# First graph walk: order of TensorE's spreads, turns and sums within a batch

**Profile.** One profiled execution on the slowest core, in us unless ns is written; L12 is line 12 of the kernel. 1 busy time (PEld: TensorE's weight loads), 2 busy tenths in 40 slices (PEclk: granted clock), 3 DMA queues, 4 the chain that ended last, 5 costly groups with the idle time before them and its releaser, 6 DMA issues. The chain is left out here.

```text
span 3768.9 us, 70869 instructions
## 1 busy us (share of the span) xinstructions
PE 2900.2 (77%) x16523; PEld 2209.6 (59%) x16524; DVE 2339.3 (62%) x7664; ACT 1372.4 (36%) x4843; POOL 1858.0 (49%) x1892
## 2 busy tenths in 40 slices
PE   8587878788878888885777766676766766599998
PEld 6466666666666666674555555455554545557666
DVE  6767666777677677785555545456665666435445
ACT  5544444444444444432222222133333421532332
POOL 0465666666656665403655555665555554501111
PEclk9799998999889898997778887777877777599999
DMA  5455666656656665413444653533322333532230
GB/s 191 136 162 159 166 161 164 162 162 165 161 159 163 163 164 159 132 44 89 114 114 118 200 165 82 152 85 84 81 79 79 84 83 85 187 119 71 93 110 12
DMA packets 210444, 476.63 MB, mean 126 GB/s; under 512 B 46797, under 2 KB 96473, under 8 KB 210218
## 3 DMA queue, kind: packets, MB, share of 16 engines
q0 software_dynamic: 119696, 367.15, 35.8%
q1 hardware_dynamic: 76030, 93.51, 7.7%
q10 hardware_dynamic: 14492, 13.40, 1.1%
HBM read 414.65 MB, written 64.16 MB: 127 GB/s over the span
## 5 line engine op out<-in xcount | busy, mean ns | idle before, releaser
L1256 POOL DMA_INDIRECT weights<-table,w_idx x880 | 841.0, 956 | 727.5 <-issue 282.3
L769 POOL DMA_INDIRECT w_G<-table,w_idx x880 | 892.1, 1014 | 611.0 <-issue 277.3
L898 PE MATMUL PS<-w_G,w_S 128*128 128x260 f32 x3520 | 990.2, 429 | 92.6 <-DVE ACC L986 66.7
L898 PEld LDWEIGHTS PS<-w_G,w_S 128*128 128x128 f32 x3520 | 703.3, 211 | 216.9 <-issue 52.5
L1463 PE MATMUL PS<-weights 128*128 128x257 f32 x1760 | 610.0, 486 | 221.8 <-DVE ACC L1660 110.1
L1463 PEld LDWEIGHTS PS<-weights 128*128 128x128 f32 x1760 | 389.6, 243 | 338.6 <-issue 221.9
L986 DVE TENSOR_TENSOR ACC<-ACC,PS 128x520 f32 x464 | 320.5, 691 | 287.1 <-PE PS L898 216.2
L974 DVE TENSOR_TENSOR w_G<-w_G 128x512 f32<-128x512 f32 x660 | 445.2, 702 | 25.8 <-ACT w_G L799 5.9
L810 ACT ACTIVATE w_G<-w_G 128x64 f32<-128x64 f32 x1760 | 444.0, 339 | 0.0
L1660 DVE TENSOR_TENSOR ACC<-ACC,PS 128x257 f32 x464 | 196.3, 423 | 322.0 <-remote 118.2
L1284 ACT ACTIVATE w_PW<-w_Z 128x4 f32<-128x4 f32 x220 | 45.6, 207 | 906.2 <-DVE w_Z L1645 724.9
(11 more groups left out here) (324 smaller groups left out, 3745.8 us busy)
## 6 DMA issues: line engine op xcount, KB each, us to landing
xbuf<-XR SPq DMA_DIRECT2D x8, 2064.0 KB
weights<-in_L_ffn_w SPq DMA_DIRECT2D x16, 1024.0 KB, 8.5
XR<-xbuf SPq DMA_DIRECT2D x7, 2064.0 KB, 8.8
w_G<-table,w_idx POOLq DMA_INDIRECT x880
weights<-table,w_idx POOLq DMA_INDIRECT x880
table<-ACC SPq DMA_DIRECT2D x49, 260.0 KB
table<-row ACTq DMA_DIRECT2D x49, 129.0 KB, 2.2
weights<-table SPq DMA_DIRECT2D x49, 129.0 KB
```

What stands on the lines that cost most here:

```text
L769: pool.indirect_dma_start(G[:, r, b, :], None, table, IndexOn(ap=idx[:, r, b:b + 1], axis=0)).then_inc(fetched[r], 16)
L898: last = pe.matmul(PS[:, 2 * j + a, 0:W // layer.banks], lhsT, rhs, start=b == slots[0], stop=b == slots[-1])
L1256: pool.indirect_dma_start(G[:, r, b, :], None, table, IndexOn(ap=idx[:, r, b:b + 1], axis=0)).then_inc(fetched[r], 16)
```

**Timings so far.**

- median of 3 runs: 3768.58 us (3768.05 to 3772.3)
- profiled execution, its own time: 3770.63 us
- its span in the profile: 3768.9 us
- mean granted TensorE clock, whole span: 0.854
- TensorE busy: 2900.2 us (77%)
- VectorE busy: 2339.3 us (62%)
- GpSimd busy: 1858.0 us (49%)
- ScalarE busy: 1372.4 us (36%)

**Computes.**

```python
h = (x @ W).reshape(n, heads, out_ch)
a_src = jnp.sum(h * att_src[None], axis=-1)
a_dst = jnp.sum(h * att_dst[None], axis=-1)
e = jax.nn.leaky_relu(a_src[src] + a_dst[dst], NEG_SLOPE)
m = jax.ops.segment_max(e, dst, num_segments=n)
p = jnp.exp(e - m[dst])
denom = jax.ops.segment_sum(p, dst, num_segments=n)
alpha = p / denom[dst]
out = jax.ops.segment_sum(h[src] * alpha[..., None], dst, num_segments=n)
```

**Modification.** In the step of TensorE in the first walk, the spread for batch n+2 and the turn for batch n+3 are issued ahead of both sums of batch n. Before, the spread stood between the two sums and the turn behind them.

```diff
             def step(b):
                 n, r = b.n, b.slot(RING)
                 t, mine = tiles_of(pe, b.back(-2)), steps_of(b)
-                for step_ in mine[:len(mine) // 2]:
+                spread_nodes(b.back(-2), t)
+                turn(n + 3, (r + 3) % RING)
+                for step_ in mine:
                     sum_up(n, r, *step_)
-                spread_nodes(b.back(-2), t)
-                for step_ in mine[len(mine) // 2:]:
-                    sum_up(n, r, *step_)
-                turn(n + 3, (r + 3) % RING)
```

**Forecast.** A new spread-to-spread loop, 6.8 us or 7.15 us at clock 0.90, was taken to bound the first walk: 0.5 us a batch over 6.64, 110 us over 217 batches, giving 3,880 us, range 3,730 to 4,120 us.

**Effect.** Run time went up by 4.0%.

| | before | after |
|---|---|---|
| median of 8 runs each | 3771.05 us (3768.05 to 3775.57) | 3922.61 us (3907.98 to 3932.15) |
| ratio after / before | | 1.0397, 95% interval 1.0381 to 1.0414 |
| profiled execution, its own time | 3770.63 us | 3917.38 us |
| its span | 3768.9 us | 3915.7 us |
| mean granted TensorE clock, whole span | 0.854 | 0.848 |

The change made the kernel slower by 151.6 us. The forecast was 3,880 us within 3,730 to 4,120 us.

What follows compares the result with a forecast made beforehand.

Steps and rivals of the forecast that it cites:

- the early spread closes a loop, slower by 0.5 us a batch: First walk: spread-to-spread loop across TensorE, VectorE and ScalarE takes 7.15 us against 6.64, 110 us over 217 batches; slower 0.72.
- the first sum itself: Term of the new loop in the first walk: TensorE's first sum of a batch, put in at 1.97 us.
- The 0.82 us until the signal: Term of the new loop: from the end of the first sum's records at 915.30 to its signal at 916.12.
- a signal that comes only behind the second sum: Worse case in the first walk: first sum's signal comes only after the sum behind it; loop grows by nearly 2 us.
- the wait of the copy for the turn: First walk before: ScalarE's copy idles 3.21 us for turned tiles, closing the loop; the change was to remove this wait.
- the time could end on the other side, at 3,640 us: First sum's signal at once, TensorE at full clock: loop about 6.0 us, 0.6 us a batch saved; chance of faster 0.24.
- no work is added or removed: Beyond the 110 us nothing is added or removed; VectorE's and ScalarE's own work fits within the new loop.

**Why the time rose, and what the prediction had right and wrong.**

**The cause.** The change closes a loop across three engines. TensorE spreads the logits' terms for the next batches only after ScalarE copied a turned tile; ScalarE copies only after it weighed the batch before; the weights wait for VectorE's logits; and these stand behind the merge of the first sum. With the spread issued ahead of both sums, the first sum comes behind the spread, and each batch has to go once around: spread, turn, first sum, merge, logits, weights, copy, next spread. In the changed kernel's timeline one round is 6.78 us; the walk's periods are 7.34 us on average instead of 6.64, and 219 of them make the 152 us by which the walk grew, of 151.6 us in all. Before, a spread, the second sum, a turn and the next first sum stood between the first sum and the next spread, and covered the same links.

Three measurements carry this. Moving the spread alone gave 1.0453 times the time before, moving the turn alone 0.9979. Cutting the loop in the changed kernel, by copying ahead of the weights or by making the logits ahead of the merge, brought its 1.0397 down to 1.0116 and 1.0131. And with the gathers replaced by plain transfers the change still cost 305 us (3,657.29 against 3,352.26 us), with one round seen at 5.90 us where the order of before needed 4.37, at a granted clock of 0.97 and 0.98.

**That the early spread closes a loop, slower by 0.5 us a batch:** right in its mechanism, low in size. The prediction added the links up to 6.8 us, or 7.15 us at the clock's mean of 0.90, and forecast 110 us; measured were 7.34 us and 152 us. Over 215 batches of the changed kernel the links are, on average: 1.17 us from the spread to the first sum, 2.60 for the records of the sum ahead of the merge, 0.91 from their end to the merge, 0.61 to the logits, 1.12 to the weights, 0.14 to the copy and 0.74 to the next spread, 7.29 us together. The undersized term is the first sum itself, for which 1.97 us were put in, or 2.2 at the clock of 0.90. It takes 1.99 us in the 126 batches in which the clock was full all through it, but 3.36 us in 77 in which it was lower (0.58 on average), and in the other 12 two sums stand ahead of the merge and take 4.11. One batch at the low clock follows, with TensorE idle for 5.29 us ahead of it; first the stretch's busy time (PE, PEld, DVE, ACT, POOL, clock, DMA share, GB/s), then its timeline:

```profile
183.59:187.00 3.41, 3.32 (x21) 2.77 (x22) 1.89 (x4) 1.88 (x8) 2.15 (x3) 0.50 0.70 205
```

```profile
183.59 1.06 PE L882 MATMUL PS<-w_parts,w_ST 128*128 x12 [5.29 <-ACT w_ST L793]
...
184.98 6.07 PE L898 MATMUL PS<-w_G,w_S 128*128 128x260 f32 x16
...
188.90 0.70 DVE L984 TENSOR_TENSOR ACC<-ACC,PS 128x520 f32 x1 [3.42 <-PE PS L898]
```

Here the merge starts 3.92 us after the first sum, where the prediction had 2.79 us for the sum and its signal. The 0.82 us until the signal were near the average of 0.91 by luck: they were read off between a sum's end and a copy that in truth waited for an older turn, and single batches differ widely. The batches with a full clock wait 1.36 us for the signal and the slower ones 0.29, so the first take 7.09 us a round and the second 7.47. In the batch at 906.49 us the sum and its signal take 3.10 us, in another, whose first sum starts at 1002.70 us and is merged at 1007.20, 4.5 us. Without gathers they take 2.27 us on average. The prediction named a signal that comes only behind the second sum as the way to a worse time; the merge starts after the second sum's records end in 41 of the 215 batches.

**That the wait of the copy for the turn is what closes the loop before, and that the change takes it away:** this is the step that failed. The wait did go (392.9 us of ScalarE's idle time ahead of the copy became 0.0), but it was a symptom. With the turn moved up alone the wait shrank to 77.4 us, and the kernel took 0.9979 times the time before. What paced the batches before, by their timeline, is a loop through GpSimd: it issues four gathers, TensorE's signals arrive only about a microsecond after these, however old they are, and the next gathers wait for them. One batch of the kernel before (start, length, engine, line, operation, idle time before and its releaser):

```profile
910.34 0.95 POOL L769 DMA_INDIRECT w_G<-table,w_idx  x1 [1.52 <-PE PS L898]
...
911.28 1.99 PE L898 MATMUL PS<-w_G,w_S 128*128 128x260 f32 x8
...
914.10 0.96 POOL L769 DMA_INDIRECT w_G<-table,w_idx  x1 [0.30 <-issue]
...
916.17 0.70 DVE L986 TENSOR_TENSOR ACC<-ACC,PS 128x520 f32 x1 [1.94 <-PE PS L898]
...
916.82 0.94 POOL L769 DMA_INDIRECT w_G<-table,w_idx  x1 [1.77 <-PE PS L898]
```

The merge at 916.17 reads the sum whose records end at 913.27, and VectorE had idled 1.94 us for it. The copy at 916.12 reads a turn whose records end at 913.50, and GpSimd's next gather at 916.82 starts 0.7 us behind the same release. All three are let go at 916.1, 1.06 us after the fourth gather's issue ended at 915.06. The 4.72 us of four gathers, those 1.06 us and 0.7 us to the next gather are the 6.48 us from 910.34 to 916.82, one batch. Over the walk the four gathers take 4.98 us on average and the way from there to the next gather 1.62 us, and the 175 merges for which VectorE waited over 0.3 us started 2.09 us on average after the records of their sum ended. With the gathers replaced by plain transfers from SyncE the order of before fell to 4.64 us a batch on average and the kernel from 3811.39 to 3352.26 us. Where VectorE still waited for a merge, it started 0.15 us after the records. That run takes away both parts, the late signals and GpSimd's own time for the gathers. Of the 459 us at most about 300 are the signals', by the estimate that prompt signals would leave GpSimd 5.28 us a batch.

**That the time could end on the other side, at 3,640 us:** it would have needed the first sum's signal at once. That case was given a round of 6.0 us, and with no gathers the round is 5.98 us on average, so its size was right. Its conditions aren't met while the gathers run: the merge starts 0.91 us after the sum's records on average (0.15 without gathers), and the granted clock during the first sum is 0.84.

**That no work is added or removed:** right. The matmul records are the same in number, and neither VectorE nor ScalarE nor the data (the DMA share fell from 0.60 to 0.54) has more to do. TensorE's clock, which the prediction took at its mean in the kernel before, fell from 0.90 to 0.87 over the walk.

**What stays open.** Both cuts of the loop end 1.2 and 1.3% above the kernel before, with batches of 4.4 to over 10 us in turn. Late signals in long batches are seen, but what they are worth by themselves there wasn't measured. Nor was it measured how many of the 152 us come from TensorE's lower clock and how many from the loop at a full clock; in the batches with a full clock the round is still 7.09 us. Nor was it tried whether GpSimd's writing of the gathers' descriptors or their queue holds the signals back: the plain transfers took away both. The amount of data isn't it, since they moved 228 GB/s beside TensorE's prompt signals, against 161 GB/s in the kernel before.

The Trainium skill, in "DMA: Bandwidth & Descriptors" (SWDGE vs HWDGE vs iDMA), says that GpSimd writes descriptors for its DMAs into rings in SBUF, while those issued from SyncE use no such ring. That fits the difference between the two kinds of run; no run here separates it from the queue itself.

**What to carry to other kernels.**

Before moving an instruction up on one engine, follow what it produces through the other engines' program orders back to its own next turn: if the way passes something that now stands behind it, its length is the new period, whatever the engines' busy shares. The wait that the profile shows last ahead of an instruction need not be the one that paces the loop; a kernel with that wait alone taken away tells. And where several engines are released in the same tenth of a microsecond by signals of different age, look for what holds the signals.

**What the runs showed of the hardware.**

TensorE's signals can come long after its records end while GpSimd issues indirect gathers. In the kernel with the turn alone moved, a spread whose records ended at 901.36 us signalled at 908.81, with the signals of a turn and of two later sums within the next 0.25 us; in the kernel before, 115 of 220 copies started over 2 us after the records of their turn ended. With plain transfers from SyncE in place of the gathers and the same order it was 4 of 220, and in both orders the merges for which VectorE had to wait started 0.15 us on average after the records of their sum ended (2.09 in the kernel before).

The Trainium skill, in "TensorE: Matmul & The Clock Gate" (Part 3, The mechanism, under "What overlaps and what doesn't"), states that matmuls end strictly in program order, so that one increment on the last is enough. The burst agrees in its order: spread, turn, sum, sum. The Trainium skill's "Perfetto Trace Analysis" (Summary: the profiler window per engine type) calls the profiler's end of a TensorE instruction an estimate that leaves the semaphore's way out; here 7.45 us lay between the spread's end and its signal, so the start of the consumer, not the end of the matmul's record, has to be read.

A gather of 128 rows of 2,080 bytes mostly takes 0.95 us of GpSimd (1.01 on average in the kernel before) and 0.30 us until the next.

The two levels of TensorE's clock show in the same instructions: the eight matmuls of a sum took 1.99 us at a granted clock of 1.00 and 3.78 us at 0.50.
